# Output projection's bias: from two TensorE products a batch to one GpSimd addition on the residual

## The edit

The two bias products of the projection go. The bias is loaded once, spread over all 128 partitions, into `bo_all`. In each step GpSimd waits for x of batch c and adds the bias to it in place, between the first two scatters and the first layer norm's scale; VectorE waits for that addition instead of for the load.

```diff
@@ -193,6 +193,7 @@
         aT_hi = sb("aT_hi", [P, TT, DC, P], F16)
         aT_lo = sb("aT_lo", [P, TT, DC, P], F16)
         res = sb("res", [P, 2, TT, D])
+        bo_all = sb("bo_all", [P, D])
         x1 = sb("x1", [P, 2, TT, D])
         st2 = sb("st2", [P, TT, 6])
         mv2 = sb("mv2", [P, TT, 2])
@@ -272,6 +273,7 @@
         pt_done, pt_copied = sem("pt_done"), sem("pt_copied")
         pv_done, norm_done = sem("pv_done"), sem("norm_done")
         aT_done, aT_hi_done, aT_lo_done = sem("aT_done"), sem("aT_hi_done"), sem("aT_lo_done")
+        bo_loaded, res_biased = sem("bo_loaded"), sem("res_biased")
         proj_done, x1_done = sem("proj_done"), sem("x1_done")
         stat2_done, mv2_done, ve2_done, rs2_done, xn2_done = (sem("stat2_done"), sem("mv2_done"), sem("ve2_done"),
                                                               sem("rs2_done"), sem("xn2_done"))
@@ -343,6 +345,7 @@
             for p0 in (0, 32):
                 for w, c0, n in (("bv", B_V, D), ("bo", B_O, D), ("gb", B_G, E), ("bq", B_Q, D), ("bk", B_K, D)):
                     sp.dma_start(brow[p0:p0 + 1, c0:c0 + n], io[w].rearrange("(a n) -> a n", a=1)).then_inc(b_loaded, 16)
+            sp.dma_start(bo_all[:, :], bcast(io["bo"], 0, P)).then_inc(bo_loaded, 16)
             for n in range(2):
                 sp.dma_start(b1st[:, n, :], io["b1"].rearrange("e (f p) -> (e f) p", p=P)[n * P:(n + 1) * P, :]).then_inc(b_loaded, 16)
 
@@ -488,6 +491,11 @@
                     pool.wait_ge(tok_done, e.n + 1)
                 if e.exists():
                     scatter(e, 0)
+                if c.exists():
+                    if c.n == 0:
+                        pool.wait_ge(bo_loaded, 16)
+                    pool.wait_ge(res_loaded[c.par], 16 * (c.pair + 1))
+                    pool.tensor_tensor(res[:, c.par, :, :], res[:, c.par, :, :], bcast(bo_all[:, :], 1, TT), ALU.add).then_inc(res_biased, 1)
                 if a.exists():
 
                     pool.wait_ge(mv1_done, TT * (a.n + 1))
@@ -816,8 +824,7 @@
                     for t in range(TT):
                         po = ps_c[:, D * t:D * t + D]
                         for k in range(DC):
-                            three(po, aT_hi[:, t, k, :], aT_lo[:, t, k, :], w_hi[:, 3, k, :], w_lo[:, 3, k, :], k == 0, False)
-                        ins = pe.matmul(po, c16[:, 3, :], brow16[:, B_O:B_O + D], start=False, stop=True)
+                            ins = three(po, aT_hi[:, t, k, :], aT_lo[:, t, k, :], w_hi[:, 3, k, :], w_lo[:, 3, k, :], k == 0, k == DC - 1)
                     ins.then_inc(proj_done, 1)
                 if a.exists():
                     pe.wait_ge(x_loaded[a.par], 48 * (a.pair + 1))
@@ -1124,7 +1131,7 @@
                     ins.then_inc(top_done, 1)
                 if c.exists():
                     dve.wait_ge(proj_done, c.n + 1)
-                    dve.wait_ge(res_loaded[c.par], 16 * (c.pair + 1))
+                    dve.wait_ge(res_biased, c.n + 1)
                     if after(c.n - 1):
                         dve.wait_ge(x1_stored[c.par], 16 * c.pair)
                     dve.scalar_tensor_tensor(x1[:, c.par, :, :].rearrange("p t d -> p (t d)"), ps_c[:, :], 1.0 / WS,
```

## The program it belongs to

```python
def attention(q_in, ctx, group_prob, mask):              # 16 heads of 16, context of 77 rows
    q, k, v = heads(q_in @ wq + wq_b), heads(ctx @ wk + wk_b), heads(ctx @ wv + wv_b)
    logits = q @ k.T / sqrt(16) + (1 - mask) * -1e9
    attn = softmax(logits) * group_prob
    return merge(attn @ v) @ wo + wo_b

def reference(x, ctx, group_prob, mask, ...):
    x = x + attention(layernorm(x), ctx, group_prob, mask)
    return x + moe(layernorm(x))                         # 32 experts, 2 per row, capacity 1229, F = 1024
```

## Baseline

| | before |
|---|---|
| profiled execution | 2905.63 us |
| its span | 2903.8 us |
| PE busy | 2806.0 us (97%), 26626 instructions |
| PEld busy | 2147.2 us (74%) |
| DVE busy | 2079.3 us (72%), 5717 instructions |
| ACT busy | 1706.2 us (59%), 4291 instructions |
| POOL busy | 1805.8 us (62%), 2188 instructions |

### Its profile

The page is one execution under the profiler, slowest core; times in us unless marked ns, Lnnn a source line. Parts: engine busy times, 40 slices in busy tenths (PEclk is TensorE's granted clock), DMA queues, the critical chain, the costliest instruction groups (busy, mean ns, idle before and its releaser), DMA issues.

```text
span 2903.8 us, 73433 instructions
## 1 busy us (share of the span) xinstructions
PE 2806.0 (97%) x26626; PEld 2147.2 (74%) x26626; DVE 2079.3 (72%) x5717; ACT 1706.2 (59%) x4291; POOL 1805.8 (62%) x2188
## 2 busy tenths in 40 slices
PE   6999999999999999579999999999999999999998
PEld 5888888888888888456767767677676767767676
DVE  6888888888888888646566665666657566675664
ACT  5878888888888888534444444444444444444443
POOL 3666666676676776655565565656656566565654
PEclk9999999999999999889999999999999999999999
DMA  2443334333333333275557666667656667666662
GB/s 73 116 116 92 92 92 91 88 94 93 89 91 89 92 92 91 63 146 122 117 123 112 129 118 118 125 111 129 119 119 128 117 121 114 129 120 116 124 112 31
DMA packets 506301, 308.80 MB, mean 106 GB/s; under 512 B 354508, under 2 KB 454580, under 8 KB 505908
## 3 DMA queue, kind: packets, MB, share of 16 engines
q1 hardware_dynamic: 436820, 221.48, 32.3%
q0 software_dynamic: 69120, 82.62, 19.7%
HBM read 164.67 MB, written 76.02 MB: 83 GB/s over the span
## 4 chain that ended last, share of the span: by engine, by line
PE 55%; issue 1%; DVE 1%; ACT 1%; DMA 1%; POOL 0%; SPq 0%; ACTq 0%; POOLq 0%; DVEq 0%
PE ps_s L743 9%; PE ps_s L744 9%; PE ps_s L745 9%; PE ps_t L745 6%; PE ps_t L743 6%; PE ps_t L744 6%; PE ps_v L745 3%; PE ps_v L743 3%; PE ps_v L744 3%; PE ps_c L745 1%; PE ps_c L744 1%; PE ps_c L743 1%; DVE sb_z L1265 0%; ACT sb_g L692 0%; PE ps_b L925 0%
## 5 line engine op out<-in xcount | busy, mean ns | idle before, releaser
L692 ACT ACTIVATE sb_g<-ps_s,sb_b1e 128x512 f32<-128x512 f32 (+1 forms) x768 | 458.3, 601 | 401.2 <-PE ps_s L745 396.1
L743 PE MATMUL ps_s<-sb_xT,sb_w_hi 128*128 128x512 f16 (+1 forms) x1536 | 520.1, 339 | 36.0 <-DMA sb_xT<-sb_xg 25.3
L543 POOL DMA_INDIRECT out_x<-sb_y,sb_toki x320 | 507.4, 1585 | 59.2 <-issue 59.2
L591 ACT ACTIVATE sb_xg<-ps_s,sb_mn 128x77 f32<-128x77 f32 x2048 | 467.2, 342 | 107.5 <-DVE sb_mn L1029 79.8
L744 PE MATMUL ps_s<-sb_xT,sb_w_hi 128*128 128x512 f16 (+1 forms) x1536 | 518.3, 337 | 0.0
L745 PE MATMUL ps_s<-sb_xT,sb_w_lo 128*128 128x512 f16 (+1 forms) x1536 | 518.1, 337 | 0.0
L542 POOL TENSOR_TENSOR sb_spare<-sb_spare 1x1 f32<-1x1 f32 x320 | 186.2, 582 | 519.6 <-ACT sb_y L702 519.6
L702 ACT ACTIVATE sb_y<-sb_z,sb_eww 128x256 f32<-128x256 f32 x320 | 162.7, 508 | 538.0 <-DVE sb_z L1265 538.0
L1245 DVE TENSOR_TENSOR sb_h_lo<-sb_g,sb_h_hi 128x512 f16<-128x512 f32 (+1 forms) x768 | 450.5, 587 | 26.4
L467 POOL TENSOR_TENSOR sb_xg<-sb_xg,sb_gp 128x616 f32<-128x616 f32 x256 | 355.1, 1387 | 159.6 <-ACT sb_xg L591 156.5
L744 PE MATMUL ps_t<-sb_w_lo,sb_h_hi 128*128 128x256 f16 x1536 | 418.7, 273 | 0.0
(11 more groups left out here) (174 smaller groups left out, 6706.7 us busy)
## 6 DMA issues: line engine op xcount, KB each, us to landing
sb_w1st<-in_w SPq DMA_DIRECT2D x32, 1024.0 KB, 5.3
sb_w2st<-in_w SPq DMA_DIRECT2D x32, 1024.0 KB, 5.8
sb_xin<-in_x SPq DMA_DIRECT2D x64, 256.0 KB
sb_res<-in_x SPq DMA_DIRECT2D x64, 256.0 KB, 3.3
out_x<-sb_x SPq DMA_DIRECT2D x64, 256.0 KB, 3.3
token_rows<-sb_rows SPq DMA_DIRECT2D x64, 256.0 KB, 2.8
sb_kblk<-sb_kc SPq DMA_DIRECT2D x512, 9.6 KB
sb_xg<-token_rows,sb_gidx POOLq DMA_INDIRECT x320, 3.1
```

The lines of the kernel that those rows point to most:

```text
L543: pool.indirect_dma_start(out, bass.IndirectOffsetOnAxis(toki[0:n, e % NW_SLOTS, j:j + 1], 0), y[0:n, i, :], None, compute_op=ALU.add).the ...
L591: ins = act.activation(ex[:, j % 2, SK * h:SK * h + SK], ps_s[:, h // HB, SK * (h % HB):SK * (h % HB) + SK], ACT.Exp, bias=mn[:, j % 2, h: ...
L692: act.activation(g32[:, f % 2, 0:n], up_bank(f)[:, 0:n], ACT.Gelu, bias=b1e[:, par, f:f + 1], scale=1.0 / WS).then_inc(gelu_done, 1)
L743: pe.matmul(o, a_hi, b_hi, start=first, stop=False)
```

## Expected

The prediction took the first stage's tight loop over TensorE, VectorE, ScalarE and GpSimd as the bound: about 0.2 us delay times 64, 13 us slower, with TensorE's 14 us hidden, giving 2919 us, range 2897 to 2938.

## Timing with the edit

The edit hardly moved the run time (+0.5%).

The changed kernel takes 2919.37 us (median of five runs, 2918.04 to 2923.9) against 2904.79 us (median of five as well, 2903.27 to 2908.15) before: a ratio of 1.005, 95% interval 1.0036 to 1.0065. It is about 14.6 us slower. The profiled executions' spans are 2920.0 us and 2903.8 us.

A forecast was written before the change was run, and what follows sets the result against it.

The forecast's parts named there:

- the mechanism that the prediction named: First stage: GpSimd's addition makes the layer norm's scale late, delaying ScalarE's normalisation and exponentials about 0.2 us a step.
- TensorE's saving: First stage, TensorE: removing two bias products saves 0.22 us a batch, 14 us in 64 batches, but hidden.
- The size of the addition: GpSimd, ahead of the row statistics: an addition of 128x512 elements costs an estimated 1.2 us.
- The sum: First stage: 1.2 us addition, 0.53 us GpSimd idle, 0.45 us slack; about 0.2 us left, times 64, 13 us.
- the way to the other side: First stage: GpSimd's later result still in time, TensorE's saving in full, 2893 us; faster by over 0.2% given 0.20.

## Looking back

### Why the prediction was right

**The main cause.** The change is about 14.6 us slower (2904.79 to 2919.37 us), because GpSimd's new addition of 1.28 us, made once in each of the 64 steps of the first stage, stands before the chain that computes the first layer norm's scale and shift, and ScalarE, which runs its instructions in a fixed order, has to have that shift before it can normalise and then compute the second unit's exponentials. In the stretch from 200 to 1100 us ScalarE waited 18.6 us for that shift, where before it was not seen to wait for it. With the same addition put right behind the shift that wait was 0.8 us and the kernel took 2895.92 us, 23.5 us less than the change and 6.4 us less than the kernel before on the same chip (2902.37). So the amount of GpSimd's work doesn't explain the loss; its place does. This is the mechanism that the prediction named.

**TensorE's saving is hidden, not absent.** The prediction took 0.22 us a batch for the two bias products, from the distance of their starts, 14 us in all, and held it hidden. With the products gone and no addition (so without this bias) the kernel took 2892.59 us, 11.0 us less than before on the same chip (2903.61). With the addition and the products both there it took 2920.14 us, as long as the changed kernel, which has the addition and no products: the saving is worth nothing while ScalarE waits for GpSimd.

**The size of the addition.** The prediction's estimate was 1.2 us for 128x512, between GpSimd's product of 128x616 and an addition of 128x2. The trace has 1.28 to 1.29 us, with 1.23 us from its start to the next.

**The sum.** The prediction took from the 1.2 us of addition the 0.53 us that GpSimd stood idle at this place and the 0.45 us between the shift's end and its use (its slack), and let the rest, 0.2 us, go round the loop in each of 64 steps: 13 us. With the measured 1.23 us from start to start the same sum gives 0.25 us, and the usual step (the median distance from one normalisation to the next) grew from 18.18 to 18.43 us, by 0.25 us, which times 64 is 16 us. That the forecast of 2919 us meets 2919.37 us so closely is partly luck: its 13 us are 1.6 us short of the 14.6 measured, and they were added to 2906 us (2919 less 13), 1.2 us above the 2904.79 us of the kernel before. Against a kernel with TensorE's gain (17.97 us a step) the loss is 0.46 us a step, and ScalarE's wait for the shift in a usual step is 0.44 us: the gain not realised and the delay together, in one idle time. The delay goes round because GpSimd in turn waits for ScalarE's exponentials (2.26 us in one step of the changed kernel) before it starts the scatters that stand ahead of the addition.

**Slack, not proportion.** With the bias added to one of the two row halves alone (0.73 us; the other half goes without it) the kernel took 2895.42 us, only 2.8 us more than the 2892.59 us with none. With the products gone, idle time (0.51 us) and slack (0.2 us) are 0.7 us together and took up that much. The full addition, 1.23 us, is about 0.5 us more, and 0.46 us of it went into the step. That also bears on the way to the other side that the prediction named, a shift that is later and still in time (2893 us): it needed an addition of 0.7 us and not one of 1.28.

**What slack did beside this.** In one step of the trace before and in one of the trace after, GpSimd's second scatter starts 2.45 us behind the first instead of 1.38. Before, that step was 18.34 us long, against 18.18 usually. In the changed kernel it was 19.48 us against 18.43, and ScalarE waited 1.53 us for the shift: with the slack gone, this disturbance of GpSimd went into the step. These are single steps, and what held up the scatter is not shown.

**What was not foreseen.** The prediction did not ask what VectorE would be doing beside the addition. Where the change puts it this has no price: the means of VectorE's instructions are those of before (of those that run beside the addition, the product of the values with the reciprocals 281 ns before and 280 after, the variances 159 and 159, the sum over 128x616 783 and 783). Put at the end of the step, into a stretch where GpSimd stood still for 2.24 to 2.26 us, the same addition made the kernel 2954.25 us long. There VectorE's instructions grew (a cast of 128x2 from 156 to 926 ns on average), GpSimd waited 41.4 us in all for the residual's load, which that place needs a batch earlier, and ScalarE still waited 19.1 us for the shift (both from 200 to 1100 us). That the growth is waiting for GpSimd is read from the durations in the trace and was not isolated by a run of its own; nor was its share of the loss.

### What to carry to other kernels

Work moved to an engine with idle time is paid for at the place where it stands in that engine's order: add up the idle time just before the next result that another engine needs and that result's slack; here only what went beyond the two was paid, once a step. When two chains meet before one instruction, a saving on one of them counts only as far as the other is on time, so look for a place behind the critical result before giving up the idea. For GpSimd look also at what VectorE does in those microseconds: an idle stretch of GpSimd may not be free if VectorE runs casts, or instructions with two inputs from SBUF, beside it.

### What was not expected of the hardware

A cast of 128x2 elements on VectorE took 1.38 us instead of 0.16 us, ending 0.03 us after GpSimd's product of 128x616 that ran beside it, and a subtraction of 128x512 with both inputs in SBUF took 1.49 us instead of 0.68 us beside GpSimd's addition, both with the addition at the end of the step. Over 200 to 1100 us a sum and product of 128x4 from SBUF went from 154 to 760 ns on average. A reduction of 128x128 from SBUF, one input, kept its time there (276 and 275 ns). Where the change puts the addition, the instructions of VectorE beside it kept theirs: a product with an operand in PSUM 281 ns before and 280 after, the variances 159 and 159, a sum over 128x616 from SBUF 783 and 783.
